# A graph network on one core: PSUM operands in the block build and the attention sums, and another walk of two transposing operations

## The diff under test

In placing, each search (an indirect DMA of an owner's destinations) is issued ahead of one group of eight gathers, in place of all 49 in a row. In the attention sums `best` gets four buffers; `fade` and `exw` move to PSUM; the product walks over edges innermost and the copy out walks over features innermost. In the build the row of counts is copied to PSUM once, and one-hots are made in halves, the owners' ones through a PSUM tile; that takes one of the four banks of eight blocks, so that blocks go round three banks, and a visit's spot is computed by a division by three.

```diff
-RING = 4
-UNITS = RING * BANK
+RING = 3
+UNITS = 32
+SPARE = RING * BANK
...
-            for w in range(REAL_WIN):
-                if w >= 2:
-                    pool.wait_ge(looked, w - 1)
-                nc.gpsimd.indirect_dma_start(seen[w % 2][:], None, k.dsts, At(owner_i[:, w:w + 1], 0)
-                                             ).then_inc(sought[w % 2], 16)
             for g in range(groups // 2, groups):
+                w = g - groups // 2
+                if w < REAL_WIN:
+                    if w >= 2:
+                        pool.wait_ge(looked, w - 1)
+                    nc.gpsimd.indirect_dma_start(seen[w % 2][:], None, k.dsts, At(owner_i[:, w:w + 1], 0)
+                                                 ).then_inc(sought[w % 2], 16)
                 gather(g)
...
-        best = m.sb("best", [P, 2, HEADS, CG + 1])
+        best = m.sb("best", [P, 4, HEADS, CG + 1])
-        fade = m.sb("fade", [P, R_GAT, CG + 1])
+        ps_fade = m.ps("fade", [P, 5 * 512])
+        fade = ps_fade[:, 0:R_GAT * (CG + 1)].rearrange("p (f j) -> p f j", j=CG + 1)
-        exw = m.sb("exw", [P, 2, CG, HEADS])
+        exw = m.ps("exw", [P, 2, CG, HEADS])
...
-                nc.scalar.copy(out[:, b, :, R_GAT:ROW].rearrange("p j h -> p h j"), best[:, b, :, 1:CG + 1])
-                nc.scalar.copy(out[:, b, :, 0:R_GAT].rearrange("p j f -> p f j"), work[:, b, :, 1:CG + 1]
+                nc.scalar.copy(out[:, b, :, R_GAT:ROW].rearrange("p j h -> p h j"), best[:, g % 4, :, 1:CG + 1])
+                nc.scalar.copy(out[:, b, :, 0:R_GAT], work[:, b, :, 1:CG + 1].rearrange("p f j -> p j f")
...
-                if g >= 2:
-                    v.wait_ge(copied, g - 1)
-                c.step(nc.vector.tensor_tensor_scan(flat(best[:, b]), flat(reset[:, b]), flat(score[:, b]), 0.0,
+                if g >= 4:
+                    v.wait_ge(copied, g - 3)
+                top = best[:, g % 4]
+                c.step(nc.vector.tensor_tensor_scan(flat(top), flat(reset[:, b]), flat(score[:, b]), 0.0,
                                                     ALU.add, ALU.max))
...
-                c.step(nc.vector.tensor_mul(work[:, b, 0:FEAT, 1:CG + 1].rearrange("p (h d) j -> p j h d", h=HEADS),
-                                            rows[:, s, :, 0:FEAT].rearrange("p j (h d) -> p j h d", h=HEADS),
-                                            over(exw[:, b], DH)))
+                c.step(nc.vector.tensor_mul(work[:, b, 0:FEAT, 1:CG + 1].rearrange("p (h d) j -> p h d j", h=HEADS),
+                                            rows[:, s, :, 0:FEAT].rearrange("p j (h d) -> p h d j", h=HEADS),
+                                            exw[:, b].rearrange("p j h -> p h j").unsqueeze(2).broadcast_to(
+                                                [P, HEADS, DH, CG])))
...
+            nc.vector.tensor_copy(ps[:, SPARE, :], k.count[:]).then_inc(counted, 1)
+            v.wait_ge(counted, 1)
...
-                count = k.count[:].unsqueeze(1).broadcast_to([P, G, P])
-                nc.vector.tensor_tensor(col_hot[:, s], count, wide(owners, g, 0, G), ALU.is_equal).then_inc(owned, 1)
-                nc.vector.tensor_tensor(row_hot[:, s], count, wide(locals_, g, 0, G), ALU.is_equal)
-                v.wait_ge(owned, g + 1)
+                half = G // 2
+                count = ps[:, SPARE:SPARE + 1, :].broadcast_to([P, half, P])
+                found = ps[:, SPARE + half:SPARE + G, :]
+                if since(g, 1):
+                    v.wait_ge(marked, g)
+                    v.sem_inc(vtick, 1)
+                nc.vector.tensor_tensor(found, count, wide(owners, g, 0, half), ALU.is_equal).then_inc(owned, 1)
+                nc.vector.tensor_tensor(row_hot[:, s, 0:half], count, wide(locals_, g, 0, half), ALU.is_equal)
+                v.wait_ge(owned, g * 3 + 1)
                 v.sem_inc(vtick, 1)
-                nc.vector.tensor_tensor(col_hot[:, s], col_hot[:, s], wide(weights, g, 0, G), ALU.mult
+                nc.vector.tensor_tensor(col_hot[:, s, 0:half], found, wide(weights, g, 0, half), ALU.mult
+                                        ).then_inc(owned, 1)
+                nc.vector.tensor_tensor(row_hot[:, s, half:G], count, wide(locals_, g, half, G), ALU.is_equal)
+                v.wait_ge(owned, g * 3 + 2)
+                v.sem_inc(vtick, 1)
+                nc.vector.tensor_tensor(found, count, wide(owners, g, half, G), ALU.is_equal).then_inc(owned, 1)
+                v.wait_ge(owned, g * 3 + 3)
+                v.sem_inc(vtick, 1)
+                nc.vector.tensor_tensor(col_hot[:, s, half:G], found, wide(weights, g, half, G), ALU.mult
                                         ).then_inc(marked, 1)
...
-                nc.scalar.copy(stage[:, s].rearrange("p u f -> p (u f)"), bank(n)).then_inc(evicted, 1)
+                nc.scalar.copy(stage[:, s].rearrange("p u f -> p (u f)"), bank(n % RING)).then_inc(evicted, 1)
```

More of the change, by code:

```diff
@@ L1074, in scores @@
                 if g:
-                    c.did(nc.vector.tensor_copy(score[:, b, :, 0], best[:, 1 - b, :, CG]))
+                    c.did(nc.vector.tensor_copy(score[:, b, :, 0], best[:, (g - 1) % 4, :, CG]))
                 else:
@@ L1086, in scores @@
                     v.wait_ge(faded, g - 1)
-                c.did(nc.vector.tensor_sub(drop[:, b], best[:, b, :, 0:CG], best[:, b, :, 1:CG + 1]))
-                c.step(nc.vector.tensor_sub(under[:, b], score[:, b, :, 1:CG + 1], best[:, b, :, 1:CG + 1]))
+                c.did(nc.vector.tensor_sub(drop[:, b], top[:, :, 0:CG], top[:, :, 1:CG + 1]))
+                c.step(nc.vector.tensor_sub(under[:, b], score[:, b, :, 1:CG + 1], top[:, :, 1:CG + 1]))
                 nc.vector.scalar_tensor_tensor(gap[:, b, :, 1:CG + 1], drop[:, b], 0.0, reset[:, b, :, 1:CG + 1],
@@ L1102, in sums @@
                 c.wait()
-                c.step(nc.vector.tensor_mul(work[:, b, 0:FEAT, 1:CG + 1].rearrange("p (h d) j -> p j h d", h=HEADS),
-                                            rows[:, s, :, 0:FEAT].rearrange("p j (h d) -> p j h d", h=HEADS),
-                                            over(exw[:, b], DH)))
+                c.step(nc.vector.tensor_mul(work[:, b, 0:FEAT, 1:CG + 1].rearrange("p (h d) j -> p h d j", h=HEADS),
+                                            rows[:, s, :, 0:FEAT].rearrange("p j (h d) -> p h d j", h=HEADS),
+                                            exw[:, b].rearrange("p j h -> p h j").unsqueeze(2).broadcast_to(
+                                                [P, HEADS, DH, CG])))
                 v.sem_inc(taken, 1)
                 v.wait_ge(faded, g + 1)
-                nc.vector.tensor_tensor_scan(flat(work[:, b]), flat(fade[:]), flat(work[:, b]), 0.0,
+                nc.vector.tensor_tensor_scan(flat(work[:, b]), flat(fade), flat(work[:, b]), 0.0,
                                              ALU.mult, ALU.add).then_inc(summed, 1)
@@ L1120, in _ @@
             c.did(nc.vector.tensor_copy(k.tail[:, 0:R_GAT], work[:, b, :, at]))
-            c.step(nc.vector.tensor_copy(k.tail[:, R_GAT:ROW], best[:, b, :, at]))
+            c.step(nc.vector.tensor_copy(k.tail[:, R_GAT:ROW], best[:, (CGROUPS - 1) % 4, :, at]))
 def attention_carry(nc, k, name):
@@ L2051, in _ @@
             c.did(nc.vector.tensor_scalar(shift[:], shift[:], float(P), None, ALU.mult))
-            c.step(nc.vector.tensor_scalar(spot_i[:], at_i[:], UNITS - 1, None, ALU.bitwise_and))
-            c.step(nc.vector.tensor_copy(spot[:], spot_i[:]))
+            c.did(nc.vector.tensor_copy(at[:], at_i[:]))
+            c.step(nc.vector.tensor_scalar(spot_i[:], at_i[:], 3, None, ALU.arith_shift_right))
+            c.step(nc.vector.tensor_scalar(spot_i[:], spot_i[:], 171.0, None, ALU.mult))
+            c.step(nc.vector.tensor_scalar(spot_i[:], spot_i[:], 9, None, ALU.arith_shift_right))
+            c.step(nc.vector.scalar_tensor_tensor(spot[:], spot_i[:], -float(SPARE), at[:], ALU.mult, ALU.add))
             fours = spot[:].rearrange("p (w q) -> p w q", q=BANK_UNITS)
@@ L2134, in build_blocks @@
         ps = m.ps("ps", [P, UNITS, P])
-        landed, cleared, marked, owned, zeroed, done, evicted, opened = (
-            m.sem(x) for x in ("landed", "cleared", "marked", "owned", "zeroed", "done", "evicted", "opened"))
+        landed, counted, cleared, marked, owned, zeroed, done, evicted, opened = (
+            m.sem(x) for x in ("landed", "counted", "cleared", "marked", "owned", "zeroed", "done", "evicted", "opened"))
         stored = [m.sem(f"stored{s}") for s in range(2)]
@@ L2222, in both @@
                     act.sem_inc(atick, 1)
-                nc.scalar.copy(stage[:, s].rearrange("p u f -> p (u f)"), bank(n)).then_inc(evicted, 1)
+                nc.scalar.copy(stage[:, s].rearrange("p u f -> p (u f)"), bank(n % RING)).then_inc(evicted, 1)
                 act.wait_ge(evicted, g + 1)
                 act.sem_inc(atick, 1)
-                nc.scalar.copy(bank(n), zeros[:]).then_inc(zeroed, 1)
```

(9 more changed lines are left out.)

## The program it belongs to

```python
def gat_layer(h, src, dst, ew, W, al, ar, b, n_nodes):
    feat = (h @ W).reshape(n_nodes, H, Dh)            # 4 heads of 32
    el, er = jnp.sum(feat * al[None], -1), jnp.sum(feat * ar[None], -1)
    e = jax.nn.leaky_relu(el[src] + er[dst], NEG_SLOPE)
    m = jax.ops.segment_max(e, dst, num_segments=n_nodes)
    ex = jnp.exp(e - m[dst])
    s = jax.ops.segment_sum(ex, dst, num_segments=n_nodes)
    a = ex / jnp.maximum(s[dst], 1e-20) * ew[:, None]
    out = jax.ops.segment_sum(a[:, :, None] * feat[src], dst, num_segments=n_nodes)
    return jax.nn.elu(out + b.reshape(1, H, Dh)).reshape(n_nodes, H * Dh)

h = gat_layer(gat_layer(x, ...), ...)
x = _layernorm(x + h)
Lf = segment_sum(edge_val[:, None] * x[edge_col], edge_row)      # second layer
Li = segment_sum(edge_val[:, None] * (Lf * x)[edge_col], edge_row)
x = _layernorm(x + (Lf + x) @ W1 + b1 + Li @ W2 + b2)
```

## The kernel as it stood

| | before |
|---|---|
| median of 3 runs | 16890.73 us (16884.18 to 16902.9) |
| the profiled execution | 16903.37 us, span 16901.6 us |
| busy share: PE, DVE, ACT, POOL | 33%, 39%, 29%, 57% |
| attention product L1103 (202 times) | 3785 ns |
| attention sum scan L1108 (202 times) | 4833 ns |
| attention fade L1034 (202 times) | 2032 ns |
| load of 16 columns of attention rows, issue to landing | 7.2 us |
| one-hot tile L2197 (510 times) | 1219 ns |
| build matmul L2252 (8160 times) | 389 ns |

### One profiled run, no edit

One profiled execution on the slowest core, in us unless ns is written; L12 is line 12 of the kernel. 1 busy time (PEld: TensorE's weight loads), 2 busy tenths in 40 slices (PEclk: granted clock), 3 DMA queues, 4 the chain that ended last, 5 costly groups with the idle time before them and its releaser, 6 DMA issues. The chain is left out here.

```text
span 16901.6 us, 153867 instructions
## 1 busy us (share of the span) xinstructions
PE 5598.7 (33%) x31198; PEld 5138.7 (30%) x31199; DVE 6588.5 (39%) x9884; ACT 4957.1 (29%) x10070; POOL 9685.1 (57%) x8608
## 2 busy tenths in 40 slices
PE   1000000000000266666630000789545445555554
PEld 0000000000000155555520000789544444355543
DVE  6802003666300466666656665430223223311212
ACT  0000001333200122222223332000266665366664
POOL 2875777888877288888840001000177776277775
PEclk9999999999999766767665555889766666665565
DMA  3345333333200244444433333558433333322224
GB/s 83 66 110 160 108 108 105 134 136 135 68 2 4 53 137 138 139 135 138 138 107 135 134 131 102 179 190 272 138 79 79 80 80 68 83 53 53 53 53 47
DMA packets 1106708, 1779.94 MB, mean 105 GB/s; under 512 B 635695, under 2 KB 762991, under 8 KB 1054229
## 3 DMA queue, kind: packets, MB, share of 16 engines
q1 hardware_dynamic: 752852, 1006.32, 18.8%
q0 software_dynamic: 281168, 503.54, 13.7%
q10 hardware_dynamic: 72432, 267.06, 4.0%
HBM read 1116.21 MB, written 658.11 MB: 105 GB/s over the span
## 5 line engine op out<-in xcount | busy, mean ns | idle before, releaser
L1373 POOL DMA_INDIRECT mean_rows<-nodes,mean_slot_index x1728 | 1634.4, 946 | 2162.9 <-DMA mean_slot_index<-top_index 1636.4
L2183 POOL DMA_INDIRECT build_rows<-gat_rows,top_src x1612 | 2226.0, 1381 | 541.5 <-issue 491.0
L807 POOL DMA_INDIRECT rec_s<-top_sorted_s,top_index x1616 | 2200.1, 1361 | 492.2 <-issue 492.2
L1373 POOL DMA_INDIRECT relate_rows<-nodes,relate_slot_index x1728 | 1633.8, 946 | 870.3 <-issue 525.6
L2252 PE MATMUL build_ps<-build_col_hot,build_row_hot 128*128 128x128 f32 x8160 | 1715.6, 389 | 1071.3 <-SPq L2159 963.0
L692 POOL DMA_INDIRECT place_rows<-gat_rows,top_src x1616 | 1715.0, 1061 | 492.7 <-issue 492.7
L2252 PEld LDWEIGHTS build_ps<-build_col_hot,build_row_hot 128*128 128x128 f32 x8160 | 1559.4, 278 | 1227.5 <-issue 1198.4
L1161 PE MATMUL carry_ps<-top_ident,top_tail 128*128 128x128 f32 x2 | 0.9, 448 | 5547.4 <-PEq L180 5547.4
L1161 PEld LDWEIGHTS carry_ps<-top_ident,top_tail 128*128 128x128 f32 x2 | 0.4, 182 | 5547.7 <-issue 5547.7
L1493 PE MATMUL mean_ps_sum<-mean_msg,mean_hot 128*128 128x192 f32 x3456 | 1079.2, 500 | 1199.0 <-ACT mean_msg L1417 1193.4
L1493 PEld LDWEIGHTS mean_ps_sum<-mean_msg,mean_hot 128*128 128x128 f32 x3456 | 1006.3, 315 | 1271.7 <-issue 1271.7
(11 more groups left out here) (399 smaller groups left out, 12052.7 us busy)
## 6 DMA issues: line engine op xcount, KB each, us to landing
spread_chunks<-blocks SPq DMA_DIRECT2D x686, 448.0 KB, 4.1
states<-attend_out SPq DMA_DIRECT2D x202, 1088.0 KB, 4.9
attend_rows<-gat_nat SPq DMA_DIRECT2D x202, 1056.0 KB, 7.2
blocks<-build_stage ACTq DMA_DIRECT2D x301, 512.0 KB
gat_nat<-place_rows ACTq DMA_DIRECT2D x202, 528.0 KB, 2.8
gat_nat<-build_rows SPq DMA_DIRECT2D x372, 198.0 KB
mean_rows<-in_edge_attr SPq DMA_DIRECT2D x864, 64.0 KB
gat_nat<-build_rows SPq DMA_DIRECT2D x124, 264.0 KB
```

The source lines that it names most:

```text
L807: nc.gpsimd.indirect_dma_start(k.rec_s.rearrange("p t r -> (p t) r"), At(k.index[:, col:col + 1], 0), k.sorted["s"][:, col, :], None).then ...
L1373: nc.gpsimd.indirect_dma_start(gathers[:, s, t, :], None, table, At(slot_index[:, s, t:t + 1], 0)).then_inc(gathered[s], 16)
L2183: nc.gpsimd.indirect_dma_start(rows[:, s, c, :], None, k.gat_rows, At(k.src[:, col:col + 1], 0)).then_inc(gathered[s], 16)
```

## A guess before measuring

GpSimd's queue of indirect transfers was taken to bound three of four touched stages, a VectorE-ScalarE round the later attention pass. Savings of 120 + 450 + 500 + 480 = 1,550 us gave 15,340 us, range 15,080 to 15,760.

## Timing with the edit

The kernel now needs 10.4% less time.

The median falls from 16887.46 us (16878.48 to 16902.9) to 15130.74 us (15127.9 to 15135.6), 1,757 us less (medians of four executions each): a ratio of 0.8959, 95% interval 0.8944 to 0.8975. The profiled executions have spans of 16901.6 and 15126.2 us.

The account below looks back on a forecast made before the run.

Parts of the forecast that it names:

- eight gathers between two searches hide GpSimd's waits: Placing edges: eight gathers put between searches hide nearly all 49 waits for VectorE's look, saving about 120 us.
- the scatter ends it, and operands in PSUM free the scatters: First attention pass: VectorE's two longest operations, with one input in PSUM, no longer hold up 1616 scatters, saving about 500 us.
- something for the small operations: First attention pass: small operations still cost scatters some time, allowed for in the 500 us; no separate size given.
- the gathers come free and VectorE becomes the limit: Build: 1612 freed gathers need about 2,050 us, VectorE 2,250 us for 510 groups and becomes the limit; 480 us saved.
- The feared way to a slower kernel: PSUM operands don't free GpSimd, PSUM accesses slow VectorE, attention gains vanish: about 17,300 us; chance of slower 0.03.
- halves (one-hots made by two operations of half the length) are a cost: Build: three VectorE operations of 1.22 us become six halves of about 0.69 us with more waits, some 4.4 us a group.
- the wait for the copy two groups back goes: Later attention pass: four buffers remove the score scan's wait for ScalarE's copy; groups take about 11.8 us, saving 450 us.
- Strided reads in place of strided writes gain a part: Attention passes: strided reads replacing strided writes bring only part of a gain in the product and the copy; no separate size.

## Afterwards

### Why the prediction was right, and where its terms were mis-sized

The main cause of the 1,757 us is that GpSimd's indirect transfers are no longer held up by VectorE: this brings the 638 us of the first attention pass and the build's 598, and four buffers of `best` bring nearly all of the later pass's 409. A transfer that starts while VectorE works with two inputs in SBUF finishes, as a rule, only after that operation; with one of the two in PSUM it passes as fast as beside an idle VectorE. With only the two attention operands `fade` and `exw` put back in SBUF, the kernel took 15801.83 us and the first pass 2,734 us against 2,061. With the build's one-hots made by whole operations in SBUF again, the kernel took 15732.13 us, the build 2,842 us against 2,243, and the mean gather 1382 ns against 946. With nearly whole operations of up to 1214 ns and one input in PSUM, the gather took 953 ns and the build 2,152 us. The Trainium skill, "SBUF — State Buffer", section "Who interferes with whom", says that a VectorE instruction with two SBUF inputs contends with a GpSimd instruction that reads SBUF, and one with at most one SBUF input doesn't outside its two-port modes. The trace agrees, for transfers whose indices lie in SBUF: 1382 ns against 953.

Step by step:

- *Placing: eight gathers between two searches hide GpSimd's waits, 120 us.* Right: 114 us in the trace, and with the 49 searches issued in a row again the kernel took 15231.41 us, 101 more.
- *First pass: the scatter ends it, and operands in PSUM free the scatters, 500 us.* The mechanism was right, the term too small: 638 us. The prediction took off something for the small operations that still have two SBUF inputs. They cost nothing to be seen: 317 scatters pass in 400 us beside VectorE and 317 beside an idle one. Those operations last 0.2 to 0.3 us each.
- *Build: the gathers come free and VectorE becomes the limit, 480 us.* The direction and the new limit were right: TensorE's idle time of 632 us in the stage is put down to VectorE for 594.6 us of it, and the stage took 2,243 us where 2,250 were forecast. The saving was 598 us. The term was mis-sized at its start: 1612 gathers of 1.72 us are 2,772 us, so that the prediction's own figures give 2,772 - 2,250 = 522 us, not 480, and the stage before lasted 2,841 us from the load of its plan on, not 2,772. The feared way to a slower kernel, PSUM accesses slowing VectorE beside TensorE, didn't come: a half took 680 to 700 ns with PSUM and 684 to 716 in SBUF.
- *Build: halves (one-hots made by two operations of half the length) are a cost, PSUM is the gain.* This holds only as the two stand together. With halves and both inputs in SBUF the build took 2,371 us, 471 less than with whole ones in SBUF: a gather can slip in after 0.69 us in place of 1.22. So the two remedies overlap. PSUM alone, at nearly whole length, saves 690 us; halves alone 471; both 598, because halves with their waits make VectorE the limit. The kernel with nearly whole operations and PSUM took 15050.24 us in its one execution, 80 less than the change itself.
- *Later pass: the wait for the copy two groups back goes, and the load that follows the copy makes a round 11.8 us, 450 us.* The wait was the cause: with two buffers put back alone, the pass took 1,677 us against 1,279 and the kernel 15519.69 us. The load of attention rows is the new limit: VectorE waits 286.7 us for it ahead of the first operation of a group, over both passes. What was mis-sized is the round, 1,279/101 = 12.7 us with the pass's start and end, which makes 409 us. A likely reason is that the prediction counted on a part of a gain in the product and the copy out, and there was none; no run separates this.
- *Strided reads in place of strided writes gain a part.* This step failed: the product takes 3830 ns against 3785 (3860 with both inputs back in SBUF) and the copy out 3919 against 3960. The new walks move the stride from the written tile to the read one, and the operations take as long.

The saving was 138 us over the forecast in the first pass and 118 over it in the build, 41 under it in the later pass and 6 in placing. So the forecast of 15,340 us was 209 us too slow, and it lay in its range without the errors having to cancel. The 14 us in stages that the change doesn't touch are less than the 25 us by which executions of the kernel before differ.

### What to carry to other kernels

When indirect transfers on GpSimd bound a stage, compare their rate beside a busy VectorE with their rate beside an idle one; if they differ, put one input of VectorE's long operations in PSUM, and if there is no room, cut the operations shorter. Doing both isn't better by itself: shorter operations add waits on VectorE, and in the build PSUM at nearly whole length saved 690 us where halves in PSUM saved 598. Making VectorE faster without this can make such a stage slower: with four buffers, the new walks and the operands in SBUF the first pass took 2,734 us against 2,699. After a wait has been removed, follow the round on to what comes next (here the load behind the copy) before counting the whole wait as gain, and don't count on a transposing walk that only moves the stride from one side to the other.

### What the runs showed of the hardware that was not expected

The hold isn't shared time but a wait at the transfer's start. In the build before the change (timeline; the gather and the operations beside it):

```profile
7005.31 1.22 DVE L2200 TENSOR_TENSOR build_col_hot<-build_col_hot,visits_weights 128x1024 f32<-128x1024 f32 x1
7005.39 1.96 POOL L2183 DMA_INDIRECT build_rows<-gat_rows,top_src  x1 [0.30 <-issue]
...
7006.45 1.22 DVE L2196 TENSOR_TENSOR build_col_hot<-top_count,visits_owners 128x1024 f32<-128x1024 f32 x1
```

The gather starts 0.08 us into one operation, and ends at 7007.35, 0.82 us after that operation's end and while the next, also with two SBUF inputs, is running until 7007.67. So an operation that follows doesn't hold it again. The stage's 300 gathers that start beside an idle VectorE, and are then met by such an operation, bear this out: 9 in 10 took 0.94 to 0.95 us, as long as those that met none. This fits the large gain of halves in SBUF, which leave VectorE's total work about as it was (mean gather 1089 ns against 1382).

The product took as long with a stride on the read side (528 bytes) as on the written side (68 bytes): 3785 ns over 2,048 elements is 1.85 ns each, 3830 is 1.87. The build's whole one-hot, another operation, which writes contiguously, takes 1219/1024 = 1.19. The Trainium skill, "SBUF — State Buffer", section "Door 1: The DMA port swizzle", says that each access that crosses into a new line of 16 bytes pays a penalty. The trace fits this for both sides, but that the stride makes the difference isn't shown: no run has the product without one.
